# A four-layer attention kernel: the second layer takes two batches at a time, and its q and k projections and two MLPs use split products

### Which function is being tuned?

```python
# layer 1, for each of 16 batches; z, u: 128 x 256
for s in (0, 1):                                # halves of the 256 positions
    qkv[s] = Wqkv[s] @ z[:, s] + Winj[s] @ u[:, s]       # 3072 x 128
q, k, v = heads(qkv)                            # 16 heads of 64, 256 positions
p = softmax((q + r_w_bias) @ k.T / 8)           # 256 x 256 in each head
x1 = z + Wo @ (p @ v) + bo
out = layernorm(x1)
# MLP of layers 2 and 3, 16 x 128 tokens
y = gelu(norm(x) @ w1 + b1) @ w2 + b2           # w1: 256 x 1024, w2: 1024 x 256
```

### Which lines change?

Layer 1 takes pairs of batches: a step is a pair of sixteen slots, a slot is two heads of one batch. A q or k group is one block of 128 rows for both batches, over both halves of the positions. Its weights and inputs are split into fp32r halves: the weights once, in eight pieces, at the start of the layer (high halves by ScalarE, low halves by VectorE and GpSimd, four pieces each), the inputs once for each pair. v's projection stays in fp32. The tiles of q and k halves become two deep instead of one whole batch. The output projection and the tail of the layer norm run at 512 columns, once for each pair.

```diff
-                    for mm in range(2):
-                        f0 = (0 if kind[0] == "q" else H * D) + (2 * kind[1] + mm) * P
-                        for s in range(2):
-                            o = bank[:, mm * L + s * P:mm * L + (s + 1) * P]
-                            pe.matmul(o, w["wq"][s][:, f0:f0 + P], z[:, p, s * P:(s + 1) * P], start=True, stop=False)
-                            last = pe.matmul(o, w["wi"][s][:, f0:f0 + P], u[:, p, s * P:(s + 1) * P], start=False, stop=True)
+                    t = kind[1]
+                    if isinstance(b, int) and b == 0:
+                        split_weights(2 * (t // 2) + (kind[0] == "k"))
+                    f0 = (H * D if kind[0] == "k" else 0) + t * P
+                    for s in range(2):
+                        o = bank[:, s * L:(s + 1) * L]
+                        for n, (m_hi, m_lo) in enumerate(((z_hi, z_lo), (u_hi, u_lo))):
+                            s_hi, s_lo = (tile[:, 2 * s + n, f0:f0 + P] for tile in (w_hi, w_lo))
+                            m_hi, m_lo = (tile[:, p, s].rearrange("p b t -> p (b t)") for tile in (m_hi, m_lo))
+                            pe.matmul(o, s_hi, m_hi, start=(n == 0), stop=False)
+                            pe.matmul(o, s_hi, m_lo, start=False, stop=False)
+                            last = pe.matmul(o, s_lo, m_hi, start=False, stop=(n == 1))
...
-    J_GROUPS = [("q", 0), ("k", 0), ("q", 1), ("v", 0, 0), ("k", 1), ("v", 1, 0), ("q", 2), ("k", 2), ("v", 0, 1), ("q", 3), ("v", 1, 1), ("k", 3)]
+    FIRST = {14: ("q", 0), 15: ("k", 0)}
+    for t in range(1, M):
+        FIRST[2 * t - 2], FIRST[2 * t - 1] = ("q", t), ("k", t)
+    V_SLOTS = [14, 15, 0, 1, 4, 5, 6, 7]
...
-    TAIL_SLOT = {2: WO, 3: MEAN, 4: VAR, 5: BCAST}
+    TAIL_SLOT = {3: WO, 8: MEAN, 9: VAR, 11: BCAST}
```

```diff
+            def thrice(o, stationary, moving, start, stop):
+                (s_hi, s_lo), (m_hi, m_lo) = stationary, moving
+                pe.matmul(o, s_hi, m_hi, start=start, stop=False)
+                pe.matmul(o, s_hi, m_lo, start=False, stop=False)
+                return pe.matmul(o, s_lo, m_hi, start=False, stop=stop)
...
-                        last = pe.matmul(H[m % 4][:], w["w1"][:, kt, m * P:(m + 1) * P], xnT[:, kt, :], start=(kt == 0), stop=(kt == KT - 1))
+                        cols = slice(m * P, (m + 1) * P)
+                        last = thrice(H[m % 4][:], (w1_hi[:, kt, cols], w1_lo[:, kt, cols]), (xnT_hi[:, kt, :], xnT_lo[:, kt, :]), kt == 0, kt == KT - 1)
                     last.then_inc(h_ready, 1)
-                if new is not None:
-                    prepare(new)
+                pe.wait_ge(w_lo_ready, len(pieces))
                 for pair in range(G // 2):
+                    if pair == 1 and new is not None:
+                        prepare(new)
...
-                            last = pe.matmul(Y[pair][:, k, :], hT[:, m, g * P:(g + 1) * P], w["w2"][:, m, :], start=(m == 0), stop=(m == M - 1))
+                                pe.wait_ge(h_lo_ready, per_batch(i, M, m + 1 + RING))
+                            last = thrice(Y[pair][:, n, :], (hT_hi[:, m, tokens], hT_lo[:, m, tokens]), (w2_hi[:, m, :], w2_lo[:, m, :]), m == 0, m == M - 1)
...
+                def high(m):
+                    act.wait_ge(h_done, per_batch(i, M, m + 5))
+                    act.activation(hT_hi[:, m, :], h[:, m % RING, :], ACT.Copy).then_inc(h_hi_ready, 1)
+
                 for m in range(M):
                     act.wait_ge(h_ready, per_batch(i, M, m + 1))
-                    act.activation(hT[:, m, :], H[m % 4][:], gelu, bias=w["b1"][:, m:m + 1]).then_inc(h_done, 1)
+                    act.wait_ge(h_lo_ready, per_batch(i, M, m + 1))
+                    act.activation(h[:, m % RING, :], H[m % 4][:], gelu, bias=w["b1"][:, m:m + 1]).then_inc(h_done, 1)
+                    if m:
+                        high(m - 1)
+                high(M - 1)
```

More of the change, by code:

```diff
@@ L882, in before_of_parity, with of_pair, piece @@
             return Batch(b.reg, b.plus // 2, b.times // 2) if isinstance(b, Batch) else b // 2
+        def of_pair(ap, b):
+            return ap.rearrange("(n b) p l -> n b p l", b=B2)[index(b)]
+        def piece(ap, n):
+            at = (n % 2) * H * D + (n // 2) * 2 * P
+            return ap[:, :, at:at + 2 * P]
         @block.sync
         def _(sp):
-            sp.sem_inc(stored, 16)
+            sp.sem_inc(stored, 32)
             def load(b, last_use):
@@ L892, in load @@
                     sp.wait_ge(x1_ready, per_batch(last_use, 1, 1))
-                sp.dma_start(z[:, parity(b), :], src[index(b)]).then_inc(zu_loaded[parity(b)], 16)
-                sp.dma_start(u[:, parity(b), :], ctx_in[index(b)]).then_inc(zu_loaded[parity(b)], 16)
+                for to, ap in ((z, src), (u, ctx_in)):
+                    for bb in range(B2):
+                        sp.dma_start(to[:, parity(b), :, bb, :], of_pair(ap, b)[bb].rearrange("p (s t) -> p s t", s=2)).then_inc(zu_loaded[parity(b)], 16)
             def store(b):
                 sp.wait_ge(out_ready, per_batch(b, 1, 1))
-                sp.dma_start(dst[index(b)], out[:]).then_inc(stored, 16)
+                for bb in range(B2):
+                    sp.dma_start(of_pair(dst, b)[bb], out[:, bb * L:(bb + 1) * L]).then_inc(stored, 16)
             load(0, None)
             load(1, None)
-            with sp.Fori(0, NB // 2 - 1) as reg:
+            with sp.Fori(0, NB2 // 2 - 1) as reg:
                 for half in range(2):
@@ L906, in _ @@
                     store(b)
[L907 to L909 removed]
+            store(NB2 - 2)
+            store(NB2 - 1)
+            sp.wait_ge(stored, 32 * NB2 + 32)
             if prefetch:
@@ L914, in _, with split_weights, project @@
         def _(pe):
-            def project(b, g):
-                kind = J_GROUPS[g]
-                bank, p = J[g % 2], parity(b)
+            def split_weights(n):
+                if n < BY_DVE:
+                    pe.wait_ge(w_lo_ready[0], n + 1)
+                else:
+                    pe.wait_ge(w_lo_ready[1], n - BY_DVE + 1)
+            def project(b, kind):
+                g, p = J_AT[kind], parity(b)
+                bank = J[g % 2]
                 if g == 0:
-                    pe.wait_ge(zu_loaded[p], per_batch(before_of_parity(b), 32, 32))
+                    pe.wait_ge(zu_ready, per_batch(b, 2, 2))
@@ L934, in project @@
-                last.then_inc(j_ready, 1)
[L936 to L941, removed]
+                    _, bb, s, c = kind
+                    cols = slice(c * 512, (c + 1) * 512)
+                    pe.matmul(bank[:], z[:, p, s, bb, :], w["v"][:, 2 * s, cols], start=True, stop=False)
@@ L973, in attend, with output @@
                 last.then_inc(pv_done, 1)
+            def output(b, part):
+                if part == 0:
+                    pe.wait_ge(l_used, per_batch(b, NL, WO + 1))
+                    pe.wait_ge(c_used, per_batch(b, M, M + 1))
+                for t in range(part * M // 2, (part + 1) * M // 2):
+                    last = pe.matmul(LB[:], w["wo"][:, t, :], attT[:, t, :], start=(t == 0), stop=(t == M - 1))
+                if part == 1:
+                    last.then_inc(l_ready, 1)
             def into_l(b, g):
@@ L976, in into_l @@
                 pe.wait_ge(l_used, per_batch(b, NL, g + 1))
[L977 to L982, removed]
+                if g == MEAN:
+                    last = pe.matmul(LB[:], ones[:], x1[:], start=True, stop=True)
@@ L983, in into_l @@
                 elif g == VAR:
                     pe.wait_ge(sq_ready, per_batch(b, 1, 1))
-                    for c in range(2):
+                    for c in range(4):
                         last = pe.matmul(LB[:, c:c + 1], sq[:, c * P:(c + 1) * P], ones[:, 0:1], start=True, stop=True)
@@ L993, in step @@
             def step(old, b, new):
-                for p in range(SLOTS):
+                for slot in range(SLOTS):
+                    which = new if early(slot) else b
                     if b is not None:
[L996 to L1003, removed]
-                        transposes(old, SLOTS - 1)
[L1005 to L1014, removed]
+                        scores(b, slot)
+                    if which is not None and slot in FIRST:
+                        project(which, FIRST[slot])
+                    if old is not None and slot in (2, 3):
+                        output(old, slot - 2)
+                    if old is not None and TAIL_SLOT.get(slot, WO) != WO:
+                        into_l(old, TAIL_SLOT[slot])
+                    if old is not None and slot == 0:
+                        transposes(old, SLOTS - 1)
+                    if b is not None and slot >= 1:
+                        transposes(b, slot - 1)
+                    if which is not None and slot in SECOND:
+                        project(which, SECOND[slot])
+                    if old is not None and slot < 2:
+                        attend(old, SLOTS - 2 + slot)
```

(179 more changed lines are left out.)

296 lines of the change are left out of this document (143 added, 153 removed).

### Where does the old version spend its time?

How to read it: one execution, slowest core, us unless ns; L and a number is a source line. 1 busy time by engine, 2 the same in 40 slices (tenths; PEclk the granted TensorE clock), 3 DMA queues, 4 the chain that set the end, 5 groups by cost and what they waited for, 6 DMA issues and landing times. The chain is left out here.

```text
span 3010.6 us, 51288 instructions
## 1 busy us (share of the span) xinstructions
PE 2726.6 (91%) x18104; PEld 2213.4 (74%) x18104; DVE 1547.1 (51%) x3138; ACT 1284.5 (43%) x3930; POOL 919.8 (31%) x894
## 2 busy tenths in 40 slices
PE   5777766999999999988999888999999999999969
PEld 3555655777777777766777557898998898999846
DVE  5888884454545455445666216544445544444421
ACT  1222221555555555544666224454444444444411
POOL 2333332444444444433555002221222322121100
PEclk8878877999999999998999899999999999999989
DMA  6221221000000000001000212000000000000020
GB/s 200 57 60 42 56 63 52 13 8 9 8 6 11 6 11 6 9 4 43 28 30 25 67 63 85 15 22 8 29 15 15 15 15 22 8 15 3 19 98 21
DMA packets 67526, 96.42 MB, mean 32 GB/s; under 512 B 8977, under 2 KB 52769, under 8 KB 66209
## 3 DMA queue, kind: packets, MB, share of 16 engines
q1 hardware_dynamic: 66032, 84.40, 9.5%
q0 software_dynamic: 1328, 9.96, 0.8%
HBM read 79.67 MB, written 14.68 MB: 31 GB/s over the span
## 5 line engine op out<-in xcount | busy, mean ns | idle before, releaser
L1121 POOL TENSOR_TENSOR l_prob<-l_prob,l_rinv 128x512 f32<-128x512 f32 x256 | 263.4, 1039 | 455.8 <-DVE l_rinv L1054 455.8
L1174 ACT ACTIVATE l_prob<-l_S,l_negmax 128x256 f32<-128x256 f32 x512 | 235.5, 472 | 127.2 <-DVE l_negmax L1050 123.4
L2308 ACT ACTIVATE l_k<-l_J,columns 128x512 f32<-128x512 f32 x128 | 88.0, 688 | 355.1 <-PE l_J L1909 355.0
L2175 DVE TENSOR_TENSOR l_att_lo<-l_C,l_att_hi 128x512 fp32r<-128x512 f32 x128 | 88.6, 692 | 261.1 <-ACT l_att_hi L2329 261.1
L932 PE MATMUL l_J<-l_z,region 128*128 128x128 f32 x1024 | 212.3, 289 | 10.2 <-DMA l_u<-ctx_dram 10.2
L2322 ACT ACTIVATE l_prob<-l_S,l_negmax 128x129 f32<-128x129 f32 x512 | 181.4, 368 | 89.2 <-DVE l_negmax L2160 81.5
L2247 POOL TENSOR_TENSOR l_learned<-l_prob,l_rinv 128x4 f32<-128x4 f32 x128 | 26.0, 203 | 612.9 <-DVE l_rinv L2171 610.5
L933 PE MATMUL l_J<-l_u,region 128*128 128x128 f32 x1024 | 199.2, 276 | 0.0
L1060 DVE COPY l_probT<-l_T 128x512 f32<-128x512 f32 x128 | 88.6, 692 | 214.2 <-PE l_C L972 206.7
L1478 POOL TENSOR_TENSOR l_prob<-l_prob,l_rinv 128x512 f32<-128x512 f32 x128 | 132.9, 1039 | 161.8 <-DVE l_rinv L1434 159.7
L2155 DVE TENSOR_SCALAR l_q<-l_J,l_bqs 128x512 f32<-128x512 f32 x128 | 95.8, 748 | 164.2 <-PE l_J L1909 164.2
(11 more groups left out here) (280 smaller groups left out, 7365.2 us busy)
## 6 DMA issues: line engine op xcount, KB each, us to landing
region<-v_dram SPq DMA_DIRECT2D x32, 512.0 KB, 5.1
hidden<-l_out SPq DMA_DIRECT2D x32, 128.0 KB, 1.7
region<-l_wq_dram POOLq DMA_DIRECT2D x2, 1536.0 KB, 11.5
region<-l_wi_dram POOLq DMA_DIRECT2D x2, 1536.0 KB, 14.7
l_x<-x_dram SPq DMA_DIRECT2D x8, 256.0 KB
v_dram<-l_v SPq DMA_DIRECT2D x16, 128.0 KB, 1.9
l_x_again<-x_dram SPq DMA_DIRECT2D x8, 256.0 KB
hidden<-l_out SPq DMA_DIRECT2D x8, 256.0 KB, 5.9
```

Source lines behind the costliest of these rows:

```text
L1121: pool.tensor_tensor(pr, pr, rinv[:, n, :].unsqueeze(2).broadcast_to([P, 2, L]), ALU.mult).then_inc(prob_ready, 1)
L1174: last = act.activation(prob[:, n % 4, it, :], S[n % 2][:, it, :], ACT.Exp, bias=negmax[:, n, it:it + 1], accum_out=rowsum[:, n, it:it + 1])
```

### What were the times without the change?

| | |
|---|---|
| time, median of 3 | 3008.09 us (2999.75 to 3008.26) |
| the profiled execution | 3012.41 us, span 3010.6 us |
| busy in the span | PE 91%, DVE 51%, ACT 43%, POOL 31% |
| layer 1, 700 to 1300 us | PE busy 584.2 of 600 us; DVE 298.0, ACT 338.0, POOL 257.3; granted clock 1.00 |
| last MLP, 2895 to 3010 us | PE busy 111.1 of 115 us; ACT 25.8, DVE 21.9; granted clock 1.00 |
| before the last MLP, 2870 to 2895 us | PE busy 5.8 of 25 us |
| PE in front of the scores, until VectorE is done with k or q | 18.7 us, 28 times |
| one ScalarE copy to fp32r, 128x512 / 128x1024 | 0.60 / 1.05 us |
| one GpSimd subtraction to fp32r, 128x512 / 128x1024 | 1.27 / 2.38 us |
| one Gelu, 128x512 | 0.69 us |

### Faster or slower?

Faster: a run takes 0.8% less time than it did.

| | before | after |
|---|---|---|
| median | 3007.48 us (4 runs) | 2980.97 us (2977.34 to 2984.18, 4 runs) |
| ratio | | 0.992, 95% interval 0.9902 to 0.9938 |
| profiled execution, span | 3010.6 us | 2982.4 us |

The kernel is 27 us faster, by 0.9% of the medians. The forecast was 2935 us, 73 us faster, with a range of 2900 to 2965 us.

The account below looks back on a forecast made before the run. TensorE was taken to set the pace, busy 97% of the attention stage and of the last MLP. 3008 less 36 (attention) and 34 (MLPs) gave 2938 us, put at 2935 for perhaps overrated waits; range 2900 to 2965.

Parts of the forecast that it names:

- The forecast of the MLPs: Both MLPs: split products, less gaps and delayed starts, plus loading the last MLP's weights inside it, make them 34 us shorter.
- The forecast of layer 1: Attention of layer 1: cheaper q and k projection, less waits, weight splitting and wider tail, makes it 36 us shorter.
- the list of waits: Layer 1, slots projecting k and no v: scores wait for k's low half, about 12 us more than the present 19.
- the splitting of the weights: Start of layer 1, before the first scores: new weight halves on ScalarE and GpSimd cost some 10 us.
- the forecast for a pair: Layer 1's q and k projection: a batch's share falls from 15.1 to 11.5 us, 3.6 us from each batch.
- The size of a projection group: Layer 1's q and k projection: twelve fp32r products of 256 columns, 0.12 us apart, cost 1.44 us a group.
- The tail: End of layer 1: the wider tail costs 3 us.
- The terms of an iteration: MLPs: layers take 11.0 and 11.5 us, saving 43 us over eight iterations; gaps of about 1.5 us return 12.
- The loading inside the last MLP: Start of the last MLP: loading its weights inside it saves 7 us; splitting delays both MLP starts by 2 us each.
- The slower side: MLPs: ScalarE reloads its table at each Gelu and Copy swap, 164 us, ending near 3080 us; slower had chance 0.04.

### Why was the prediction wrong?

**The direction was right, the size was not.** The prediction was 2935 us, between 2900 and 2965; the kernel takes 2981 us, 27 us less than before instead of 73. The forecast of the MLPs nearly held (34 us; 28 in the stretches of the traces). The forecast of layer 1 did not (36 us less). With layer 1 changed and the MLPs as before, the kernel took 3012.4 us, ratio 1.0021 (1.0011 to 1.0031): layer 1's change by itself gains nothing and costs about 6 us.

**The main cause: a 3.1 us job of VectorE in the wrong slot.** For every next pair of batches VectorE subtracts the low halves of z and u, and it does so in slot 12, in front of the maxima of slot 13. Maxima, exponentials, k's high half and k's low half then run late in a row, and the scores of slot 14 wait for the last of them: TensorE stands 2.89 us. After six of the seven such waits its granted clock is at 0.50 (1.2 GHz) for some 3 to 7 us, in which a projection group takes 2.56 us instead of 1.55. With the same two subtractions in slots 6 and 7, where TensorE also has a group of v to do, the kernel took 2951.85 us, 29 us less than the changed kernel; with the subtractions left out it took 2953.22 us. So their place costs 29 us, and having them at all costs nothing that shows. (In slots 6 and 7 they also take 2.1 us instead of 3.1, since one of them no longer meets a GpSimd instruction; no run tells that part of the 29 us from the room in the slots.) The falls of the clock go with the waits: the granted clock from 700 to 1100 us is 1.00 in both those kernels and 0.97 in the changed one. By an estimate from the lengths of the pairs in these traces, a wait costs 2.7 us and a fall of the clock behind it 2.2 us more.

**The step that failed: the list of waits.** The prediction looked for waits only in the chain that was already there, the one that makes k's low half, and expected 12 us more of them. It named the splitting of the weights, which comes once, and never the splitting of the inputs, which comes in every pair: it put that term at nothing. The term was 29 us of the 38 us by which layer 1 missed (36 us less was forecast, 2 us more is what the traces show). From the profile before one could have seen that this place has little room: the scores already waited there for VectorE's signal after k's low half, 1.0 and 0.3 us in each batch, 18.7 us in all, since in those slots TensorE was done before the chain was. Of the 3.1 us put into such a chain 2.3 came out as a longer wait. The further waits for the k chain that were expected did not come: with the subtractions moved, TensorE's waits for VectorE's signal in front of the scores are 6.2 us in the whole layer, less than before, and those for exponentials 6.8. A pair then takes 96.9 us (708.42 to 1095.96 for four), 5.7 us less than two batches took before (102.6 us), and the forecast for a pair, without extra waits, was 7.2.

**The size of a projection group.** It was put at twelve starts 0.12 us apart, 1.44 us; it takes 1.55 us (911.00 to 912.55). The first product, after the scores, takes 0.23 us until the next starts instead of 0.12. Over 128 groups that is 14 us, about the 12 us that the expected waits had taken off. The two errors cancelled, and that was luck.

**Start and tail of layer 1.** The splitting of the weights was put at 10 us, which is fair as far as it was tried: with GpSimd's four pieces left out the kernel took 2973.96 us, 7 us less; what the other pieces cost was not measured. The tail was put at 3 us. From the last fp32 transposes of the layer to the first product of the next it takes 34.5 us instead of 24.1, 10 us more. The output projection of the last pair has nothing beside it and takes 7.1 us where that of the last batch took 3.7, both at a granted clock of 1.00: it has two batches to do. The next layer's first load comes later (TensorE waits 13.0 us for it instead of 9.6): from its issue to the product that needs it it is 8.0 us instead of 5.4, beside the 2 MB of MLP weights whose load is now issued at that time. That these weights are the reason is argued from the timeline, not tried. The rest, 3.6 us, is in the other steps of the wider layer norm.

**The MLPs.** The terms of an iteration held: 31 us less were forecast for the eight of them (43 from the products, 12 back for gaps), and the two MLPs are 30.2 us shorter. An iteration of the last MLP takes 24.9 us instead of 28.4: the first layer's products 10.9 us (forecast 11.0), the second's 11.7 (11.5), the transposes 0.9, and 1.5 us between them, of which 1.07 us is the wait for the normalised input that was foreseen. What fell short is the start. The loading inside the last MLP was to save 7 us and the splitting to cost 2 us in each, 3 us less together; the stretches ahead of the MLPs, which hold these starts, became 3.5 us longer and 1.1 us shorter, 2.4 us more together. In the last MLP the normalisation of four batches takes VectorE 5.5 us instead of 1.4, while GpSimd subtracts the low halves of the weights (all engines, changed kernel); in layer 2's MLP it takes 3.2 us instead of 1.1. That the two hold each other up here is argued from these durations; no run moved GpSimd's work:

```profile
2869.19 5.54 DVE L1790 TENSOR_SCALAR l3m_xn<-l3m_x,l3m_mv,l3m_rstd 128x256 f32<-128x256 f32 x4 [1.12 <-POOL l3m_rstd L1828]
2869.57 4.68 POOL L1837 TENSOR_TENSOR l3m_w_lo<-region_l3m,l3m_w_hi 128x1024 fp32r<-128x1024 f32 x2 [0.42 <-ACT l3m_w_hi L1858]
```

**The slower side did not come.** It was that ScalarE reloads its table at each swap of Gelu and Copy, 164 us. There are two loads of 1.28 us in both MLPs, where the kernel before had eight.

### What carries over to other kernels?

When a change splits operands, list every split by how often it runs, and look up for each in which slot its engine does it and what waits behind it there; a slot whose chain already ends after TensorE's own work has no room at the head, however idle the engine is on average (VectorE is busy 55% of this span). The same work cost nothing here in slots where TensorE has more to do. Count with TensorE a short wait as more than its length if the clock may fall after it, as it did here after 2.9 us and not after 0.9 us.

### What did the runs show of the hardware?

VectorE and GpSimd held each other up where both read SBUF. A subtraction of two 128x512 tensors in SBUF takes VectorE 0.68 us alone, and 1.66 and 1.52 us when it starts inside a GpSimd instruction; GpSimd's own scaling grew from 1.04 to 1.49 us between the two. In the three cases followed to the end VectorE finished 0.55 us after the GpSimd instruction in which it had started: GpSimd done at 866.32 and VectorE at 866.87 with the subtractions in slots 6 and 7, and 911.93 and 912.49, 913.38 and 913.93 in the changed kernel. That looks like waiting and not like sharing. The Trainium skill says the same in SBUF — State Buffer, section "SBUF: two separate sides": the port pair that VectorE and GpSimd share is "an exclusive lock, not a bandwidth split", taken by a VectorE instruction with two SBUF inputs or in a 2-port performance mode, or by a GpSimd instruction, for its whole length. The durations here agree with it. VectorE's copies out of PSUM kept 0.69 us beside GpSimd and its maxima 0.65 us each, and so did the subtraction that makes k's low half from one tensor in PSUM and one in SBUF: 0.69 us each time, always beside GpSimd's work. The normalisation of the last MLP has one tensor in SBUF as input, and it too was slower beside a GpSimd instruction, 5.54 us for 1.38; whether it runs in such a mode no run here shows.

The granted clock fell to its lower level after waits of 2.76 to 2.90 us in a stretch of otherwise full work, and not every time: after six of seven in the changed kernel, seven of seven with the MLPs as before, and six of seven with GpSimd's low halves of the weights left out. It stayed at 1.00 from 700 to 1100 us through waits of 0.6 and 0.9 us in the kernels with the subtractions moved or left out. One stretch at the lower level cost some 2.2 us.
